# Counting degrees with one-hot products inside the normalising loop of a four-layer graph network

### What does this kernel compute?

```python
N, E, D = 100000, 50000, 64
def _layernorm(x, axis=-1, eps=1e-05):
    m = jnp.mean(x, axis=axis, keepdims=True)
    v = jnp.var(x, axis=axis, keepdims=True)
    return (x - m) / jnp.sqrt(v + eps)

def gcn_conv(x, W, b, edge_index, n_nodes):          # layer 0
    h = x @ W
    s = jnp.concatenate([src, loops]); d = jnp.concatenate([dst, loops])
    deg = jax.ops.segment_sum(jnp.ones(s.shape), d, num_segments=n_nodes)
    deg_inv_sqrt = jnp.where(deg > 0, deg ** (-0.5), 0.0)
    msgs = h[s] * (deg_inv_sqrt[s] * deg_inv_sqrt[d])[:, None]
    return jax.ops.segment_sum(msgs, d, num_segments=n_nodes) + b

h = jnp.maximum(_layernorm(x), 0.0)
x = x + proj(expmap0(gcn_conv(h, W, b, edge_index, N)))
# layer 1: GIN with edge attributes; layer 2: mean by degree; layer 3: relational attention
```

### What was edited?

The first edge of each window is found by a search in two gathers, over the destinations that 128 partitions hold (a count of partitions that begin below the window, then a count within one partition), instead of by sums over the degrees. The scatters of the degrees, their reading back and the phase stats0 are gone from the branch taken. In norm0, each block now gets its degrees as column sums on TensorE of seven one-hot tiles of VectorE (four windows each, a product with a column of ones per window), and mean, variance, one ScalarE root of (variance + eps) times (degree + 1), its reciprocal and the scaled ReLU, all in one loop with a single load of x. The tables of roots and reciprocals of the degrees for the layers are made after this loop, as they were made before the old one. The row gathered per window is 144 edges instead of 128.

```diff
+        COUNTS = [MP[0], MP[1], OP[0], OP[1]]
...
-            def load_for_stats(k, s, i):
-                if i is None or i >= SLOTS:
-
-                    sp.wait_ge(centered.sem, centered.value("stats0", k - 1, 2 * (s + 1)))
-                load_rows(X, x, "stats0", k, s, i)
-
-            rotate(sp, [(load_for_stats, 0, 0)])
-
-
-            scatters_landed("degree")
-            sp.dma_start(rdeg[:, :].rearrange("p (b i) -> p b i", i=NI),
-                         deg_d.rearrange("(b p i) o -> p b (i o)", p=P, i=NI)).then_inc(flat_in, 16)
+            def degrees_from_scatters():
+                scatters_landed("degree")
+                sp.dma_start(rdeg[:, :].rearrange("p (b i) -> p b i", i=NI),
+                             deg_d.rearrange("(b p i) o -> p b (i o)", p=P, i=NI)).then_inc(degrees_in, 16)
+
+            sp.wait_ge(even_in, 1)
+            layer(sp, lambda: sp.sem_inc(passed, 1), degrees_from_scatters)
...
-            rotate(pool, [(scatter("degree", 1, deg_d), 0, 0)])
+            pool.wait_ge(parts_known, 1)
+            for t in range(7):
+                pool.indirect_dma_start(part_rows[:, t * EF:(t + 1) * EF].bitcast(i32), None, dst_p,
+                                        bass.IndirectOffsetOnAxis(ap=part_i[0:WT, t:t + 1], axis=0)).then_inc(part_rows_in, 16)
+            pool.wait_ge(starts_ready, 1)
+            for t in range(7):
+                pool.indirect_dma_start(window_dstf[:, t * ROW:(t + 1) * ROW].bitcast(i32), None, dst_w,
+                                        bass.IndirectOffsetOnAxis(ap=row_of[0:WT, t:t + 1], axis=0)).then_inc(window_dst_in, 16)
+            pool.wait_ge(even_in, 1)
+            layer(pool, lambda: pool.sem_inc(passed, 1), lambda: rotate(pool, [(scatter("degree", 1, deg_d), 0, 0)]))
...
+            pe.wait_ge(search_in, 1)
+            nc.tensor.matmul(OP[3][:, 0:P], ones[:, :], first_diag, start=True, stop=True).then_inc(search_out, 1)
...
+            pe.wait_ge(search_in, 2)
+            nc.tensor.matmul(OP[2][:, 0:4 * WT], ones[0:WT, :], starts_diag[:, 0:4 * WT], start=True, stop=True)
...
-            pe.wait_ge(counts_in, 1)
-            for a in range(2):
-                ins = nc.tensor.matmul(OP[a][:, 0:WINDOWS // 2], ones[:, :], rdeg[:, a * (WINDOWS // 2):(a + 1) * (WINDOWS // 2)],
-                                       start=True, stop=True)
-            ins.then_inc(counts_out, 1)
-            pe.wait_ge(counts_in, 2)
+            pe.wait_ge(search_in, 3)
+            nc.tensor.matmul(MP[1][:, 0:7], ones[0:WT, :], fits_f[0:WT, :], start=True, stop=True).then_inc(search_out, 1)
             for t in range(7):
                 at = t % 4 * WT
-                ins = nc.tensor.transpose(OP[t // 4][:, at:at + WT], window_dstf[:, t * P:(t + 1) * P], ident[0:WT, 0:WT])
-            ins.then_inc(counts_out, 1)
+                ins = nc.tensor.transpose(OP[t // 4][:, at:at + WT], window_dstf[:, t * ROW:t * ROW + P], ident[0:WT, 0:WT])
+            ins.then_inc(search_out, 1)
             pe.wait_ge(even_in, 1)
+
+            def counts(k, s, i):
+                if i is None or i >= SLOTS:
+                    pe.wait_ge(counts_taken.sem, counts_taken.value("norm0", k, s - 3))
+                for g in range(GROUPS):
+                    pe.wait_ge(onehot_ready.sem, onehot_ready.value("norm0", k, GROUPS * s + g + 1))
+                    for t in range(GW4):
+                        at = g * GW4 + t
+                        ins = nc.tensor.matmul(COUNTS[s][:, at:at + 1], ONEHOT[ONCE[g]][:, t * P:(t + 1) * P], ones[:, 0:1], start=True, stop=True)
+                    ins.then_inc(onehot_used.sem, 1)
+
+            layer(pe, lambda: rotate(pe, [(counts, 0, 0)]), lambda: pe.sem_inc(passed, 1))
...
+            def norm0_root(k, s, i):
+                act.wait_ge(spread_ready.sem, spread_ready.value("norm0", k, s + 1))
+                nc.scalar.activation(st[:, 8 + 2 * (s % 2) + 1, :], st[:, 8 + 2 * (s % 2), :], ACT.Sqrt).then_inc(std_ready.sem, 1)
+
+            rotate(act, [(squares_of("norm0"), 0, 0), (norm0_root, 0, 0)])
...
+            step(v.tensor_scalar(first_i, ew[:, 0:1].bitcast(i32), 7, None, ALU.arith_shift_right))
+            step(v.tensor_copy(first_w, first_i))
+            step(v.tensor_scalar(first_diag, ident[:, :], first_w, None, ALU.mult))
+            dve.sem_inc(search_in, 1)
+            dve.wait_ge(search_out, 1)
+            step(v.tensor_tensor(below, OP[3][:, 0:P].unsqueeze(1).broadcast_to([P, 7, P]), window_no.unsqueeze(2).broadcast_to([P, 7, P]),
+                                 ALU.is_lt))
+            step(v.tensor_reduce(part_f, below, AX.X, ALU.add))
+            step(v.tensor_scalar(part_f, part_f, -1.0, 0.0, ALU.add, ALU.max))
+            step(v.tensor_copy(part_i, part_f))
+            dve.sem_inc(parts_known, 1)
...
+            dve.wait_ge(part_rows_in, 16 * 7)
+            in_part = part_rows.rearrange("p (t e) -> p t e", e=EF)
+            step(v.tensor_copy(part_rows, part_rows.bitcast(i32)))
+            step(v.tensor_tensor(in_part, in_part, window_at[0:WT, :].unsqueeze(2).broadcast_to([WT, 7, EF]), ALU.is_lt))
+            step(v.tensor_reduce(start_f[0:WT, :], in_part, AX.X, ALU.add))
+            step(v.scalar_tensor_tensor(out=start_f[0:WT, :], in0=part_f[0:WT, :], scalar=float(EF), in1=start_f[0:WT, :],
+                                        op0=ALU.mult, op1=ALU.add))
+            step(v.tensor_scalar(start_f[0:WT, :], start_f[0:WT, :], float(E), 1.0 / START, ALU.min, ALU.mult))
+            step(v.tensor_copy(row_of[0:WT, :], start_f[0:WT, :]))
+            step(v.tensor_copy(whole_f[0:WT, :], row_of[0:WT, :]))
+            step(v.tensor_tensor(over_f[0:WT, :], whole_f[0:WT, :], start_f[0:WT, :], ALU.is_gt))
+            step(v.tensor_tensor(whole_f[0:WT, :], whole_f[0:WT, :], over_f[0:WT, :], ALU.subtract))
+            step(v.tensor_copy(row_of[0:WT, :], whole_f[0:WT, :]))
+            dve.sem_inc(starts_ready, 1)
+            step(v.tensor_tensor(starts_diag.rearrange("p (t w) -> p t w", w=WT), ident[0:WT, 0:WT].unsqueeze(1).broadcast_to([WT, 7, WT]),
+                                 whole_f[0:WT, :].unsqueeze(2).broadcast_to([WT, 7, WT]), ALU.mult))
+            dve.sem_inc(search_in, 1)
...
-            def stats_center(k, s, i):
-                block_ready("stats0", k, s, i)
-                center(X[s], s, nodes(sums_t, k * 4 + s))
-
-            def stats_variance(k, s, i):
-                variance("stats0", k, s, s + 1)
-
-            def stats_rstd(k, s, i):
-                dve.wait_ge(std_ready.sem, std_ready.value("stats0", k, s + 1))
-                step(v.reciprocal(nodes(rstd_t, k * 4 + s), spread_of(s, 1)))
-
-            dve.wait_ge(flat_in, 32)
-            rotate(dve, [(degree, 0, 2), (stats_variance, 1, VARIANCE_STEPS), (stats_center, 0, CENTER_STEPS),
-                         (stats_rstd, 1, 1)], step)
-            dve.wait_ge(flat_in, 48)
-            dve.sem_inc(counts_in, 1)
-            dve.wait_ge(counts_out, 1)
...
-            step(v.tensor_copy(row_of, row_f))
-            dve.sem_inc(starts_ready, 1)
...
+            dve.wait_ge(window_dst_in, 16 * 7)
+            step(v.tensor_copy(window_dstf, window_dstf.bitcast(i32)))
+            step(v.tensor_tensor(fits_f[0:WT, :], window_dstf.rearrange("p (t e) -> p t e", e=ROW)[:, :, P], window_end[0:WT, :], ALU.is_ge))
+            step(v.tensor_tensor(fits_f[0:WT, :], fits_f[0:WT, :], lead_f[0:WT, :], ALU.mult))
+            dve.sem_inc(search_in, 1)
+            dve.wait_ge(search_out, 3)
+            step(v.tensor_reduce(evenf[:, :], MP[1][:, 0:7], AX.X, ALU.add))
+            step(v.tensor_scalar(evenf[:, :], evenf[:, :], float(WINDOWS), None, ALU.is_equal))
             step(v.tensor_copy(even[:, :], evenf[0:1, 0:1]))
             dve.sem_inc(even_in, 1)
+            dve.wait_ge(search_out, 4)
+            for a, width in ((0, 4 * WT), (4 * WT, 3 * WT)):
+                step(v.tensor_tensor(local[:, a:a + width], OP[a // (4 * WT)][:, 0:width], span[:, a:a + width], ALU.subtract))
+
+            def degree_onehot(g):
+
+                def part(k, s, i):
+                    if i is None or i > 0 or g > 2:
+
+                        dve.wait_ge(onehot_used.sem, onehot_used.value("norm0", k, GROUPS * s + (g - 2 if g > 2 else (0, -2, -1)[g])))
+                    at = local[:, bass.ds((k * 4 + s) * NI + GW4 * g, GW4)]
+                    v.tensor_tensor(ONEHOT[ONCE[g]].rearrange("p (t e) -> p t e", e=P),
+                                    iota[:, :].unsqueeze(1).broadcast_to([P, GW4, P]), spread(at, GW4, P),
+                                    ALU.is_equal).then_inc(onehot_ready.sem, 1)
+                return part, 0, 0
+
+            def take_counts(k, s, i):
+                dve.wait_ge(onehot_used.sem, onehot_used.value("norm0", k, GROUPS * (s + 1)))
+                step(v.tensor_copy(nodes(rdeg, k * 4 + s), COUNTS[s][:, 0:NI]))
+                dve.sem_inc(counts_taken.sem, 1)
+
```

(143 more changed lines are left out.)

3 lines of the change are left out of this document (1 added, 2 removed).

### Where does the old version spend its time?

One profiled execution on the slowest core, in us unless ns is written; L12 is line 12 of the kernel. 1 busy time (PEld: TensorE's weight loads), 2 busy tenths in 40 slices (PEclk: granted clock), 3 DMA queues, 4 the chain that ended last, 5 costly groups with the idle time before them and its releaser, 6 DMA issues.

```text
span 5524.8 us, 72957 instructions
## 1 busy us (share of the span) xinstructions
PE 3701.1 (67%) x20059; PEld 2148.8 (39%) x20059; DVE 3821.6 (69%) x3882; ACT 1146.0 (21%) x1912; POOL 2327.2 (42%) x2400
## 2 busy tenths in 40 slices
PE   0000004998997676776775488876999999947777
PEld 0000002555554344444453255542333333336666
DVE  3433363767667277677677487776999999957777
ACT  0111000323223132232232121121111111113333
POOL 2777505544420733333310677606666666500000
PEclk9999996656556788888886566668999999979999
DMA  7321297777763454454442577742222222258886
GB/s 128 67 54 33 36 297 156 175 176 192 172 166 126 118 152 127 127 154 135 126 145 70 145 210 215 212 154 72 61 57 64 54 63 55 52 132 208 219 206 175
DMA packets 1358266, 730.00 MB, mean 132 GB/s; under 512 B 1267945, under 2 KB 1272288, under 8 KB 1357844
## 3 DMA queue, kind: packets, MB, share of 16 engines
q1 hardware_dynamic: 1088884, 612.41, 40.9%
q0 software_dynamic: 75664, 71.40, 6.1%
q10 hardware_dynamic: 193536, 44.13, 4.1%
HBM read 456.40 MB, written 279.74 MB: 133 GB/s over the span
## 4 chain that ended last, share of the span: by engine, by line
PE 34%; DVE 25%; issue 16%; POOL 9%; DMA 5%; SPq 4%; ACT 3%; ACTq 2%; DVEq 1%; POOLq 0%
DVE C L2315 9%; PE PS L1171 8%; POOL degree_d L861 7%; PE PS L1168 6%; PE PS L1187 5%; PE PS L1184 5%; DVE X L2143 3%; DMA messages_d<-GR 2%; POOL GR L869 2%; PE PS L1207 2%; PE PS L1370 2%; DVE PS L2152 2%; ACTq L1575 2%; DVE A L2168 2%; DVE A L2133 1%
## 5 line engine op out<-in xcount | busy, mean ns | idle before, releaser
L869 POOL DMA_INDIRECT GR<-h_odd,ix x1176 | 1138.9, 968 | 1264.3 <-issue 697.7
L869 POOL DMA_INDIRECT GR<-h_even,ix x784 | 767.2, 979 | 969.6 <-DVEq L2103 731.5
L2315 DVE SCALAR_TENSOR_TENSOR C<-X,relcol,PS 128x896 f32<-128x896 f32 x896 | 962.6, 1142 | 61.5 <-PE PS L1370 29.7
L1370 PE MATMUL PS<-C,WR 128*64 128x512 f32 x3584 | 862.0, 606 | 18.8 <-DVE C L2315 17.2
L2113 DVE TENSOR_TENSOR A<-PS,local 128x512 f32<-128x512 f32 x784 | 528.4, 690 | 378.4 <-PE PS L1171 245.6
L1519 ACT ACTIVATE TT<-PS 128x512 f32<-128x512 f32 x448 | 243.7, 544 | 1256.8 <-PE PS L1171 1046.1
L861 POOL DMA_INDIRECT degree_d<-GR,wx x392 | 400.4, 1021 | 198.8 <-issue 119.2
L1828 DVE TENSOR_REDUCE st<-H 128x14 f32<-128x896 f32 x280 | 290.7, 1080 | 279.6 <-ACT H L1407 272.6
L1171 PE MATMUL PS<-A 128*64 128x128 f32 x3136 | 370.8, 353 | 154.3 <-DMA A<-messages_d 84.5
L1370 PEld LDWEIGHTS PS<-C,WR 128*64 128x64 f32 x3584 | 213.1, 136 | 541.6 <-DVE C L2315 394.6
L1171 PE MATMUL PS<-A,WIN 128*64 128x128 f32 x3136 | 363.9, 346 | 82.3 <-DVE A L2113 68.8
(11 more groups left out here) (253 smaller groups left out, 5563.1 us busy)
## 6 DMA issues: line engine op xcount, KB each, us to landing
x_stream<-X SPq DMA_DIRECT2D x84, 896.0 KB, 3.9
X<-x_stream SPq DMA_DIRECT2D x84, 896.0 KB
X<-in_x SPq DMA_DIRECT2D x81, 896.0 KB
h_even<-H SPq DMA_DIRECT2D x56, 896.0 KB, 6.9
messages_d<-GR SPq DMA_DIRECT2D x112, 448.0 KB, 7.0
h_odd<-H SPq DMA_DIRECT2D x56, 896.0 KB, 5.7
H<-h_odd SPq DMA_DIRECT2D x56, 896.0 KB
A<-messages_d SPq DMA_DIRECT2D x896, 32.0 KB
```

The costliest lines, as they stand in the source:

```text
L869: pool.indirect_dma_start(G[s][:, j * D:(j + 1) * D], None, SOURCE[phase], bass.IndirectOffsetOnAxis(ap=ix[s][:, j:j + 1], axis=0)).then_i ...
L1370: ins = nc.tensor.matmul(to[half * D:(half + 1) * D, :], weights, mask[:, lo:lo + SPLIT], start=r == 0, stop=r == RP - 1 + side)
L2315: v.scalar_tensor_tensor(out=to, in0=kinds, scalar=relcol[:, r:r + 1], in1=(TPS, TPD)[side][:, 0:CW], op0=ALU.is_equal, op1=ALU.mult).then ...
```

### What were the times without the change?

| what | us |
|---|---|
| time, median of 3 runs (5525.1 to 5545.1) | 5535.25 |
| the profiled execution's own time | 5526.44 |
| its span | 5524.8 |
| TensorE / VectorE / ScalarE / GpSimd busy | 3701.1 / 3821.6 / 1146.0 / 2327.2 |
| VectorE has the tables of edges (first instruction) | 53.06 |
| TensorE's first product after the weights is taken up by VectorE | 90.59 |
| degree and stats0 begin on VectorE | 117.71 |
| degrees are back from DRAM, first product of the counts | 644.79 |
| norm0 begins on VectorE | 680.45 |
| norm0's last product of VectorE ends | 845.7 |
| GpSimd issues the first gather of layer 0 | 860.60 |

### What was expected?

GpSimd's scatters bound the front before, VectorE's loop after: first block about 158 us, 28 blocks of some 18 us, last at 668, first gather about 690, 170 us earlier; hence 5365 us, between 5310 and 5420.

### What happened to the run time?

Faster: a run takes 3.3% less time than it did.

The changed kernel takes 5346.77 us (median of 4 runs, 5339.4 to 5357.5) against 5530.18 us before (median of 4, 5522.14 to 5545.1). The ratio is 0.9671, with a 95% interval of 0.9653 to 0.969: 3.3% faster, some 183 us.

What follows compares the result with a forecast made beforehand.

Steps and rivals of the forecast that it cites:

- the start: Ahead of the new loop: the first block was estimated at about 158 us.
- the block: In the new loop: some 18 us per block, from 14.2 us of work, about 2 of waits between steps and 1.6 for products.
- the loop summed from it: New normalising loop: 28 blocks of some 18 us make about 505 us, with the last block estimated at 668 us.
- the part behind the loop: From the last block at 668 us to the first gather at about 690, with 12 us of roots and reciprocals.
- What bounds the front before: Kernel before, front: 392 GpSimd scatters hold it from 117.7 to 640 us, while VectorE's statistics finish in their shadow.
- one wait for four products: Once per block VectorE waits to reuse the last one-hot's buffer; put at 1.6 us, after seven turns of similar weight.
- The way to end slower: In the loop: VectorE waits at every one-hot, seven times 1.6; block about 28 us, loop 785, time about 5645; slower: chance 0.04.
- The search: Ahead of the loop: first product waits for the weights, VectorE's 17 us of table work slides behind 91 us, two gathers follow.
- The rest of the kernel: Layers behind the first gather: they should stay as they are, with that gather 170 us earlier.
- What the prediction took as one step: Front: the change takes the scatters, the second reading of x and the readback off the path and puts VectorE on it.

### Why was the prediction right?

The predicted time was 5365 us in a range of 5310 to 5420; measured were 5346.8. The direction, the size and what bounds the path came out. The main cause is that column sums give a block its degrees while it is still on the chip, so that the second pass over x, some 165 us, goes away. On the way to the first gather the new loop starts 41 us later than the old first pass (162.6 against 121.7 us), is 246 us shorter than both old passes with what lay between them (478 against 724), and what follows it is 19 us longer (33.7 against 14.9): together the 186 us. Three terms of the prediction were off, and that they partly cancel is luck: the start by 5 us, the block and the loop summed from it by 32 the other way, the part behind the loop by 12.

**What bounds the front before.** The prediction said that 392 scatters hold the path to 640 us and the statistics run in their shadow. In the kernel before, the last instruction of the statistics ends at 578.4 us, the last scatter 60 us later:

```profile
578.05 0.33 DVE L1867 RECIPROCAL GR<-st 128x28 f32<-128x28 f32 x1 [0.44 <-ACT st L1411]
...
637.79 0.98 POOL L861 DMA_INDIRECT degree_d<-GR,wx  x1 [0.30 <-issue]
```

With the scatters put back alone, in front of the otherwise changed loop, the kernel took 5656.7 us, 310 us more than with column sums, and the loop did not begin before 671.8 us. That step holds.

**A block of the new loop.** Predicted were 18 us: 14.2 busy, 2 of gaps, 1.6 of one wait for four products. Measured were 17.30: 13.5 busy in a window of one turn, 2.09 of the wait, and the remaining 1.7 in gaps. The wait was mis-sized by half a microsecond: the prediction put the four products at the 1.57 us of seven turns, without a reason for that number, while the four take eight records, 1.87 us, with the hand-over on either side. With a buffer of its own for the seventh one-hot and the counts taken one one-hot later the wait fell to 0.84 us and the time to 5308.8 us, so most of it came from the ring and the order together. The way to end slower, a wait at each of the seven one-hots, did not happen; there is one a block. The whole loop was put at 510 us (158 to 668) and took 478 us (162.6 to 640.7). Of the 32 us, 20 are the shorter block, 28 times 0.7, and 5 a slip of the sum, which had 505 for its 28 blocks; the rest fits the unrolled blocks at the end, which take about 16.4 us (one ReLU at 580.84 us, the next at 597.29).

**The search.** Table work was to slide behind the weights, and the first block to come at 158 us. The first search product ran at 92.1 us, and x was there at 162.6 us. This step holds within 5 us. VectorE stands idle for the last 10.47 us of it: the load of the first block is issued only behind the search's answer, at 153.38 us. No run here issues it earlier.

**Behind the loop.** Predicted were 22 us from the last block to the first gather, 12 of them roots and reciprocals. Measured were 33.7 us. Before the change 14.9 us already lay there (845.7 to 860.6), so with the 12 the sum had to be 27: 5 us were lost in adding. The roots and reciprocals take 13 us (646.75 to 659.7). The last 6 us the sum had no term for: VectorE stands idle for 6.07 us as it leaves the branch that holds the loop. A row of the kernel before shows such a gap at half the size, where VectorE leaves the branch of layer 0 (2.99 and 3.01 us behind layers 1 and 2):

```profile
1793.44 0.17 DVE L2227 MEMSET ST<- 64x129 f32 x1 [3.51 <-issue]
```

**The rest of the kernel.** It was to stay as it is, and it nearly did: 1300 us of layers 0 and 1 show VectorE busy for 843 us against 834 and TensorE for 1056 us in both. From its first gather to the first instruction of layer 1 (1793.44 us before, 1594.74 after) layer 0 took 920 us against 933, and what follows gave that back (3747 us against 3731).

**What the prediction took as one step.** It took the scatters, the readback and the second reading off the path in one sentence and charged the counting to the loop, without a price for either alone. With the counting moved to column sums but x still read twice, the kernel took 5513.1 us, a ratio of 0.9978 (0.9961 to 0.9995) to before. The swap alone is nearly neutral: a first loop of statistics and counts runs from 161.4 to 626 us, 465 us where the scatters took 522 (117.7 to 640), but it begins 40 us later for the search. The main cause of the measured outcome is the second pass over x that goes away, which lasts 166 us in that same kernel and brings its first gather 151 us behind that of the full change. It can go because a block's degrees are now there while the block is still in SBUF; scatters deliver all of them at the end. Neither half pays without the other: with one pass but scatters +2.4%, with two passes and products -0.2%, with both -3.3%. So the gain belongs to the two together; in the other order, one pass first (5656.7 us) and then column sums, it is the column sums that bring it. The counting is not free: with it left out the kernel took 5144.1 us, 203 us less, and the first gather came 195 us earlier; these are the one-hots, their gaps, and the wait, 1.25 of whose 2.09 us the fourth buffer and the later pick-up saved.

**On TensorE's side** a column sum multiplies one column, yet takes 0.44 us: two records in fp32, each 0.22 us (24 in 5.28 us), as long as one turn of 112 columns in the kernel before (7 in 1.57 us). The weight loads account for it, 0.218 us each (16 in 3.49). Fourteen records behind the loop, with weights of 64 columns and 128 moving columns, took less, 0.123 us each, with loads of 0.104; the same fourteen 5 us earlier, TensorE's first after 38 us idle, took 0.216 with loads of 0.196. What doubles these no row shows (the granted clock is 1.00 in both stretches as in the loop), but the product goes with its load each time. The Trainium skill, "TensorE: Matmul & The Clock Gate", section "LDWEIGHTS (loading the stationary operand)", says that a load's time goes by the columns of the weight and not by its rows. The trace agrees: weights of 112 and of 128 partitions by 128 columns load in 0.25 us each, one of a single column in 0.08 us.

```profile
92.14 0.50 PEld L1024 LDWEIGHTS PS<-H,ones 128*128 128x128 f32 x2 [92.14 <-DMA eps<-in_L_gnn_eps_gin]
...
140.22 0.08 PEld L1041 LDWEIGHTS PS<-ident,col 128*1 128x1 f32 x1 [5.32 <-DVEq L1868]
...
144.80 0.50 PEld L1051 LDWEIGHTS PS<-H,ones 112*128 112x128 f32 x2 [2.69 <-DVEq L1936]
...
672.97 2.74 PEld L1346 LDWEIGHTS PS<-ident,C 128*64 128x64 f32 x14 [38.12 <-DVEq L2329]
672.98 3.02 PE L1346 MATMUL PS<-ident,C 128*64 128x128 f32 x14 [38.03 <-DVEq L2329]
...
677.75 1.45 PEld L1346 LDWEIGHTS PS<-ident,C 128*64 128x64 f32 x14 [2.03 <-ACT hm_off L1647]
677.75 1.72 PE L1346 MATMUL PS<-ident,C 128*64 128x128 f32 x14 [1.75 <-ACT hm_off L1647]
```

These rows are from the timeline of the changed kernel (weights partitions*columns, then the count). So a column sum here, with the 128 by 128 one-hot as weight, pays for loading its 128 columns twice, though it multiplies only one.

### What carries over to other kernels?

A statistic that is needed per block should be made per block: what paid here was less the faster count (0.2% alone) than the pass over the data that it made needless (3.3% with it), and the count has to arrive while the block is still on chip. Before merging loops, ask what each one hides: the statistics were free in the shadow of the scatters, and a merged loop that had to wait for the scatters made the kernel 2.4% slower. In a ring of buffers whose length does not divide the parts of a block (three buffers, seven one-hots), look at the turn from one block to the next; one more buffer and a later pick-up took 38 us here (5346.8 to 5308.8).

### What did the hardware show that I had not expected?

Leaving the branch that holds the loop cost VectorE 6.07 us with nothing to wait for in the changed kernel, 5.82 us with x read twice and 3.91 us without counting; with this last loop outside of a branch, behind scatters, the gap was 0.18 us. What happens in that time no row shows. And the granted clock of TensorE was 1.00 (2.4 GHz) through the whole loop of one-column products, 345 of 477 us busy, while in the layers right behind it, busy for 1056 of 1300 us, it averaged 0.68, between the two levels (2.4 and 1.2 GHz), against 0.67 before the change.
